# Edge counts of a graph network: ScalarE's transfers issued a step later, and VectorE's pairs kept apart in the first four sets of targets

**Profiler page.** How to read it: one execution, slowest core, us unless ns; L and a number is a source line. 1 busy time by engine, 2 the same in 40 slices (tenths; PEclk the granted TensorE clock), 3 DMA queues, 4 the chain that set the end, 5 groups by cost and what they waited for, 6 DMA issues and landing times. The chain is left out here.

```text
span 4008.1 us, 83052 instructions
## 1 busy us (share of the span) xinstructions
PE 3352.3 (84%) x20322; PEld 1645.3 (41%) x20323; DVE 2760.1 (69%) x3757; ACT 1588.6 (40%) x2188; POOL 1042.8 (26%) x1056
## 2 busy tenths in 40 slices
PE   4777777678999688879989994999899989979995
PEld 2333333234444377766455552333222233332223
DVE  5988777436666466661132225999799989989995
ACT  2134566502222165541021112221588832218883
POOL 2977777755665322210000001000100000000000
PEclk9999999889999899998999997999899999989997
DMA  2255677787777587776647755111254331113343
GB/s 64 70 176 202 224 244 249 267 302 244 249 251 245 197 257 238 231 221 216 234 146 252 254 170 148 57 57 41 81 145 123 106 103 57 57 41 115 114 130 68
DMA packets 359816, 665.77 MB, mean 166 GB/s; under 512 B 134695, under 2 KB 221861, under 8 KB 358695
## 3 DMA queue, kind: packets, MB, share of 16 engines
q1 hardware_dynamic: 236288, 360.99, 28.4%
q10 hardware_dynamic: 98346, 252.14, 18.2%
q0 software_dynamic: 25088, 51.43, 4.9%
HBM read 431.49 MB, written 208.20 MB: 160 GB/s over the span
## 5 line engine op out<-in xcount | busy, mean ns | idle before, releaser
L1765 DVE SCALAR_TENSOR_TENSOR pw<-ex,c_full 128x1564 f32<-128x1564 f32 x400 | 680.8, 1782 | 35.1 <-ACT ex L1287 30.3
L1287 ACT ACTIVATE ex<-psum 128x782 f32<-128x782 f32 x800 | 610.0, 826 | 77.5 <-PE psum L2202 60.2
L841 POOL DMA_INDIRECT gat<-a_table,gidx x480 | 588.7, 1227 | 176.5 <-issue 121.7
L1727 DVE CUSTOM_DVE_ANT_0 masked<-psum,masks 128x1784 bf16<-128x1784 f32 x320 | 551.9, 1784 | 62.0 <-ACT masks L1260 43.0
L1821 PE MATMUL psum<-one_src,one_dst 128*128 x1968 | 403.9, 342 | 171.4 <-DVE one_dst L1453 99.1
L1451 DVE TENSOR_SCALAR one_src<-iota_sub,src_low 128x800 f16 x984 | 381.2, 429 | 132.5 <-PE psum L1821 70.4
L2211 PE MATMUL psum<-pw,vaug 128*32 128x391 f32 x3200 | 348.9, 508 | 29.9 <-DVE pw L1765 9.6
L1821 PEld LDWEIGHTS psum<-one_src,one_dst 128*128 x1968 | 184.3, 98 | 370.7 <-issue 286.1
L1260 ACT ACTIVATE masks<-masks,far 128x3128 bf16<-128x3128 bf16 x40 | 115.5, 2900 | 423.2 <-DMA masks<-ct_parts 423.2
L1092 ACT ACTIVATE r<-psum,vec 128x1024 f32<-128x1024 f32 x98 | 118.1, 1205 | 377.8 <-PE psum L1962 329.8
L1453 DVE SCALAR_TENSOR_TENSOR one_dst<-row_c,window_at,iota_row 128x256 f16 x492 | 234.5, 477 | 0.0
(11 more groups left out here) (350 smaller groups left out, 4893.2 us busy)
## 6 DMA issues: line engine op xcount, KB each, us to landing
c_full<-c_whole SPq DMA_DIRECT2D x80, 977.5 KB, 5.0
r_edges<-r ACTq DMA_DIRECT2D x98, 512.0 KB
r_in<-r_edges ACTq DMA_DIRECT2D x98, 512.0 KB, 3.7
c_ring<-ct_parts SPq DMA_DIRECT2D x100, 480.0 KB, 4.4
c_whole<-c_sum ACTq DMA_DIRECT2D x100, 400.0 KB
a_edges<-gat SPq DMA_DIRECT2D x148, 256.0 KB
a_in<-a_edges ACTq DMA_DIRECT2D x74, 512.0 KB, 4.4
c_ring<-ct_parts SPq DMA_DIRECT2D x100, 320.0 KB, 3.6
```

The costliest lines, as they stand in the source:

```text
L841: g.indirect_dma_start(to, None, a_table, bass.IndirectOffsetOnAxis(ap=rows, axis=0)).then_inc(landed, 16)
L1287: a.activation(ex[:, step_slot(n // 2), (n % 2) * 2 * CW:(n % 2 + 1) * 2 * CW].rearrange("p (h t) -> p h t", h=2), psum[:, o:o + 2 * BANK] ...
L1727: v.tensor_tensor_reduce(out=masked[:, n % 2, 0:count * width].rearrange("p (c t) -> p c t", c=count), in0=psum[:, first * BANK:(first + c ...
L1765: v.scalar_tensor_tensor(pw[:, step_slot(k), :].rearrange("p (h t) -> p h t", h=HQ), ex[:, step_slot(k), :].rearrange("p (h t) -> p h t", ...
```

**Old kernel.**

| what | value |
|---|---|
| device time, median of 3 | 4036.71 us (4021.42 to 4037.86) |
| time of the profiled execution | 4009.81 us |
| its span | 4008.1 us |
| TensorE busy | 3352.3 us (84%) |
| VectorE busy | 2760.1 us (69%) |
| ScalarE busy | 1588.6 us (40%) |
| GpSimd busy | 1042.8 us (26%) |
| counting stage in the span | about 84 to 784 us |

**Task.**

```python
dst = jnp.minimum((3125 * uniform((100000,)) ** 2.0).astype(jnp.int32), 99999)
_o = jnp.argsort(dst, stable=True); src = src[_o]; dst = dst[_o]
x = _layernorm(x + _L0_gnn_ref(...))   # MLP over edges: cat(x[src], x[dst]), batch norms, sum by dst
x = _layernorm(x + _L1_gnn_ref(...))   # GCN, forward and backward
x = _layernorm(x + _L2_gnn_ref(...))   # 4 steps of h + relu(tanh(agg - relu(h @ Asym.T)))
x = _layernorm(x + _L3_gnn_ref(...))   # attention over edges, 8 heads
```

**Modification.** ScalarE's two transfers of c_hi and c_sum are no longer issued right after their copies, but in the next step, after the copy to c_lo of the set before (`store_window`). The transfer of c_lo is issued after the square instead of before it. On VectorE, in the first four sets of targets (those whose number is a Python integer), the first comparison of a pair now waits, besides its free slot, until `one_ready` shows the pair before as complete. `hold` is a wait followed by an increment of a semaphore that nobody waits for; the first wait for the slot in these sets becomes one.

```diff
                 a.activation(c_sum[:, q, :].rearrange("p (h c) -> p h c", h=2), both, ACT.Copy
                              ).then_inc(S["evicted"], 1)
+
+            def store_window(w, q):
                 hold("act", act, S["evicted"], w + 1)
                 act.dma_start(whole_rows[ds(w * P, P), :], c_sum[:, q, :]).then_inc(c_stored[q], 16)
                 act.dma_start(count_rows[ds(w * P, P), :], c_hi[:, q, :]).then_inc(c_stored[q], 16)
 
-            def store_low(w, q, k):
+            def store_low(w, q, k, ahead=None):
 
                 act.wait_ge(S["lo_psum"], w + 1)
                 o = 2 * k * BANK
                 a.activation(c_lo[:, q, :].rearrange("p (h c) -> p h c", h=2),
                              psum[:, o:o + 2 * BANK].rearrange("p (h c) -> p h c", h=2)[:, :, 0:HALF], ACT.Copy
                              ).then_inc(S["lo_made"], 1)
+                if ahead is not None:
+                    store_window(*ahead)
+                after(act, S["over_ready"], w)
                 hold("act", act, S["lo_made"], w + 1)
-                act.dma_start(count_rows[ds(w * P + 4 * NP, P), :], c_lo[:, q, :]).then_inc(c_stored[q], 16)
-                after(act, S["over_ready"], w)
                 a.activation(over_out[:, :], c_lo[:, q, :], ACT.Square, accum_out=over[:, ds(w, 1)]
                              ).then_inc(S["over_ready"], 1)
+                act.dma_start(count_rows[ds(w * P + 4 * NP, P), :], c_lo[:, q, :]).then_inc(c_stored[q], 16)
 
             def evict_group(g, ms):
                 for m in ms:
                     w = GROUP * g + m
                     if not (isinstance(w, int) and w < 2):
-                        store_low(w + -2, (m - 2) % 4, (m - 2) % SETS)
+                        store_low(w + -2, (m - 2) % 4, (m - 2) % SETS, (w + -1, (m - 1) % 4))
+                    elif w:
+                        store_window(w - 1, (m - 1) % 4)
                     evict(w, (GROUP // 4) * g + m // 4, m % 4, m % SETS)
...
             for w in (NWIN - 2, NWIN - 1):
-                store_low(w, w % 4, w % SETS)
+                store_low(w, w % 4, w % SETS, (NWIN - 1, (NWIN - 1) % 4) if w == NWIN - 2 else None)
...
             def one_hots(w, p, before):
                 slot = (before + p) & (PAIRS - 1)
-                dve.wait_ge(S["slot_free"], before + p + 1)
+                if isinstance(w, int):
+                    hold("dve", dve, S["slot_free"], before + p + 1)
+                    dve.wait_ge(S["one_ready"], before + p)
+                else:
+                    dve.wait_ge(S["slot_free"], before + p + 1)
```

**Outcome.** Run time stayed within half a per cent, down by 0.45%.

The changed kernel takes 4012.59 us (median of 8, 4002.73 to 4017.45) against 4034.14 us (median of 8, 4021.42 to 4041.11) for the kernel before: a ratio of 0.9955, 95% interval 0.9938 to 0.9972. That is 21.5 us less by the medians; the ratio, which rests on all executions, puts the gain nearer 18 us, between 11 and 25.

What follows compares the result with a forecast made beforehand. The prediction placed the effect in the counting stage and, through the gathers, in the layer behind it, naming no single bound. It summed -15 -12 +8 = -19 us, from 4036.71 to 4018 us, range 3990 to 4043.

Steps and rivals of the forecast that it cites:

- ScalarE, -15 us: Late counting: transfers issued behind c_lo run under it; of TensorE's 36.7 us of c_lo waits some 15 us come back.
- The gathers, -12 us: First target sets: gaps free GpSimd's 58.61 us gather; gathers come some 20 us earlier to the layer behind, counted 12 us.
- VectorE's wait, +8 us: Counting: waiting for completion makes pairs 1.25 to 1.4 us apart, from 1.07; about 80 pairs cost 5 to 18, say 8.
- The way to the slower side: Counting: wait costs 0.3 us a pair beyond TensorE's pace, 24 us; gathers' gain vanishes; 4045 us; slower given 0.08.

**Why the prediction was right, and where its steps were not.**

The forecast was 4018 us, 19 us below the kernel before, out of three terms: -15 us for ScalarE's earlier c_lo, -12 us for the gathers, +8 us for VectorE's wait. The measured gain was 21.5 us, 4034.1 to 4012.6 us. The total held; the way to it did not, and the agreement is partly chance: all three parts reached the end only through the last gather, and their sizes there happened to add up.

**The main cause.** What sets the time is GpSimd's chain of gathers for the edge layer. They start during counting, and the first pass of the edge layer ends 20 us after the last of them starts, in the kernel before and in the changed one. What follows the pass takes the same in every kernel that was traced, 2632 to 2640 us. The change brings that last gather from 1378.2 us (in a trace of the kernel before that took 4034.2 us, its median) to 1356.6 us, 21.6 us, which is the measured gain. The other trace of the kernel before (4009.8 us) has it at 1353.9 us, so the size of the gain rests on which executions are usual, and that on the timed ones. The gain needs both parts. VectorE's new wait leaves a gap of 0.26 us at each of 79 pairs, and a gather of 58.6 us goes. In the changed kernel the 201st gather starts at 394 us, against 450 and 478 us in the two traces of the kernel before. Of that lead of 56 to 84 us most is lost again: GpSimd then stands 39.5 us for finished sets, and the 401st gather starts at 738 us, against 739 and 763 us. ScalarE's part then ends counting 25 us earlier than VectorE's wait alone lets it, and three late rounds of gathers wait for just that. With VectorE's part alone the kernel took 4029.3 us and with ScalarE's part alone 4033.7 us, no gain in either; with the late rounds let go 30 sets earlier the changed kernel took 3989.4 us.

**ScalarE, -15 us: right in mechanism and size, not in place.** TensorE's waits for c_lo fell from 36.7 to 1.3 us, and with this part alone counting ended 17 us earlier. But those 17 us did not reach the end (ratio 1.001), since the gathers were the later. Beside VectorE's wait the same part was worth 17 us (4029.3 to 4012.6 us), through the late gathers that wait for finished sets. With the late rounds let go the aggregation bounds, and it was worth 21 us (4010.4 to 3989.4 us).

**The gathers, -12 us: the step that was mis-sized, and for a reason.** I took the 6.7 us of TensorE's waits for gathered rows as their whole weight. That row came from an execution quicker than any of the others; another one shows 31.3 us there. Nor do such waits show all of it. Near the end of the pass TensorE waits for ScalarE's r (14.4 us from 1290 to 1380 us in the changed kernel), and ScalarE's queue, by the code, for the gathered rows that it has to fetch, which the trace puts down as "issue" (25.6 us). In the changed kernel TensorE is busy 13.6 of 20 us from 1330 to 1350 us, and 19.1 of 20 us where the gathers are done. By the rule below the gathers carried the whole gain.

**VectorE's wait, +8 us: too low, and paid in another place.** A pair takes 1.42 us, just above the 1.25 to 1.4 us that I gave, against 1.18 us of TensorE's pace. Over the 79 pairs that would be 19 us; with this part alone counting ended 29 us later, with both 21 us later than with ScalarE's alone. The aggregation behind counting does not pass it on: it could end 26 us later before the edge pass felt it. But the sets of targets are finished later too, and the late gathers wait for those, 39.5 us in the changed kernel and hardly at all (0.9 us) in the kernel before. That is where the cost goes; how much of those 39.5 us comes from the wait alone, no run shows.

**The sum.** I added three terms as if each reached the end. They belong to two chains of which only the later counts, and the chains touch where late gathers wait for counting. The rule that the runs bear out is this: the pass ends at the later of the last gather plus 20 us and the end of the aggregation plus 475 us. So a part that ends counting earlier gives nothing while the gathers are late for another reason, and each part alone gave nothing, where a sum would have given -15 and -4 us.

**The way to the slower side.** It had the wait cost 24 us and the gathers' gain vanish. The first half happened in counting; the second did not, as the gathers were what bound.

**Why the wait lets GpSimd through: in part open.** A slower pace alone does not do it: with a fourth comparison in place of the wait, a pair took 1.40 us without a gap, one gather took 138.9 us, and the kernel took 4084.8 us. The long gather of the kernel before ends at 147.46 us, 0.85 us after VectorE's first idle time begins (146.61 us, 0.31 us long, when the ring of eight slots is full). Of the sixteen gathers of 8 to 139 us in the thirteen traces fourteen end like this, 0.82 to 0.88 us after VectorE falls idle, be it for 0.07 us only. But the other two, of 58.6 us, ended with no idle time to be seen, three gathers of 1.0 to 1.1 us passed before the long one while VectorE had no gap, and with a gap at every fourth pair none was held in the first four sets (from 90 to 200 us 79 gathers started, against 31 in the kernel before). So a gap frees a gather that is held; what catches one is not shown. The Trainium skill, "SBUF — State Buffer", section "Who interferes with whom", states that a VectorE operation in a two-port mode and GpSimd contend for a shared pair of ports, which whoever issues first keeps for its whole instruction. No run here shows the ports; the traces agree in that GpSimd is held, and show it held for some 160 VectorE instructions, not for one.

**Still open:** why gathers are held so differently from one execution to the next. At about 190 us of the span the two traces of the kernel before have one of 8.3 us and one of 23.3 us, which makes 15 of the 24 us between those executions; no run controlled it. Behind its first four sets, where the wait ends, the changed kernel has one of 14.7 us, and up to 33.9 us were seen there with the gap at every second pair. Whether the wait would pay in later sets too was not tried.

**What to carry to other kernels.**

Ask first which of two chains ends last before terms are added: a part that is worth 17 us in its own stage was worth nothing alone, and 17 us beside the other part. Where GpSimd's indirect transfers run beside a dense stream of VectorE operations, try a gap of a quarter of a microsecond at every second or fourth group: here no gather was held where such gaps stood, and the gap need not be paid at every group. Take a second trace when the profiled execution lies outside the timed ones, and look at what a paced queue waits for once it is no longer late: here letting it go earlier was worth another 23 us.

**What the runs showed of the hardware that was not expected.**

- A gather on GpSimd can be held across many VectorE instructions, and not only until the end of one. In four executions of kernels with the old loop the first long gather took 58.58 to 58.63 us, about 55 pairs, or some 160 VectorE instructions that follow each other without idle time; with a fourth comparison in the loop, 138.86 us. Others pass in 1.0 to 1.1 us beside the same stream. The Trainium skill, "SBUF — State Buffer", section "A bandwidth-pool intuition that's wrong (but worth ruling out)", has a transfer from GpSimd's queue wait behind a VectorE copy until that operation's end plus about 115 ns; the long gathers here outlast many operations and end 0.82 to 0.88 us after VectorE falls idle, where it does.
- One gap serves more than one gather. With the gap at every pair or every second pair the gathers run in step with VectorE's pairs, one to a pair (1.42 and 1.38 us on average from 100 to 130 us); with a gap at every fourth pair they start 1.40 us apart, over three to a gap.
- ScalarE's transfers are issued while its own copy runs: two issues of 0.34 and 0.35 us start under a c_lo of 0.84 us, and c_lo follows c_sum with no idle time, where it had 1.27 us before.
- The unchanged kernel spread from 4009.8 to 4048.4 us over all executions, and its own ratio to itself came out at 0.9986. Differences under 0.2% are not to be read here.
